# Head pieces by narrow products, and smoother batch edges, in a twelve-block kernel

**Trace summary.** One profiled execution on the slowest core, in us unless ns is written; L12 is line 12 of the kernel. 1 busy time (PEld: TensorE's weight loads), 2 busy tenths in 40 slices (PEclk: granted clock), 3 DMA queues, 4 the chain that ended last, 5 costly groups with the idle time before them and its releaser, 6 DMA issues.

```text
span 1304.6 us, 12999 instructions
## 1 busy us (share of the span) xinstructions
PE 1125.1 (86%) x4766; PEld 639.2 (49%) x4766; DVE 615.9 (47%) x1049; ACT 425.2 (33%) x586; POOL 312.4 (24%) x93
## 2 busy tenths in 40 slices
PE   6996779966999967774969999999999999998558
PEld 4664335734666624543846444544454445445434
DVE  3886763244688842224442433443444444332345
ACT  3664404314555540331225332223223232232011
POOL 0000000000000000000001666646645663665000
PEclk9998799967799975885889999999989998998569
DMA  8100000030000020041000000000000000000100
GB/s 353 72 1 1 0 1 1 1 129 1 1 1 1 1 97 0 1 168 74 1 1 1 21 20 17 17 16 17 20 13 17 20 20 12 17 20 1 70 1 9
DMA packets 21366, 40.15 MB, mean 31 GB/s; under 512 B 2496, under 2 KB 18880, under 8 KB 19648
## 3 DMA queue, kind: packets, MB, share of 16 engines
q1 hardware_dynamic: 21312, 39.41, 8.1%
HBM read 39.14 MB, written 0.26 MB: 30 GB/s over the span
## 4 chain that ended last, share of the span: by engine, by line
PE 52%; DVE 6%; ACT 5%; issue 1%; POOL 1%; POOLq 0%; DVEq 0%
PE PSUM L1928 16%; PE PSUM L1932 16%; PE PSUM L1478 1%; PE PSUM L2038 1%; PE PSUM L1957 1%; PE PSUM L1963 1%; PE PSUM L1513 1%; PE PSUM L1842 1%; ACT ARENA L682 1%; PE PSUM L1898 1%; ACT ARENA L597 1%; PE PSUM L1428 1%; POOL RSTD L366 1%; PE PSUM L1976 1%; PE PSUM L2052 1%
## 5 line engine op out<-in xcount | busy, mean ns | idle before, releaser
L422 POOL TENSOR_TENSOR ARENA<-ARENA 128x2048 f32<-128x2048 f32 x64 | 288.7, 4511 | 196.3 <-ACT ARENA L682 196.3
L1287 DVE TENSOR_TENSOR ARENA<-PSUM,RK 128x512 f32<-128x512 f32 x256 | 175.4, 690 | 272.6 <-PE PSUM L1928 271.0
L1928 PE MATMUL PSUM<-ARENA,CK 128*128 128x512 f32 x512 | 258.4, 608 | 5.1 <-DVE ARENA L1287 4.3
L1932 PE MATMUL PSUM<-ARENA,CK 128*128 128x512 f32 x512 | 254.0, 599 | 5.8 <-ACT ARENA L704 3.7
L682 ACT ACTIVATE ARENA<-ARENA,CK 128x2048 f32<-128x2048 f32 x64 | 128.2, 2002 | 350.0 <-DVE ARENA L1287 350.0
L1932 PEld LDWEIGHTS PSUM<-ARENA,CK 128*128 128x128 f32 x512 | 97.4, 191 | 132.3 <-issue 112.3
L1928 PEld LDWEIGHTS PSUM<-ARENA,CK 128*128 128x128 f32 x512 | 97.9, 195 | 127.7 <-issue 98.4
L366 POOL TENSOR_TENSOR RSTD<-VE,MHALF 128x4 f32<-128x4 f32 x15 | 15.1, 1009 | 542.4 <-DVE VE L750 542.4
L1446 PE MATMUL PSUM<-WK,CT 128*128 128x512 f32 x256 | 124.1, 607 | 0.0
L452 ACT ACTIVATE SQ<-PSUM 128x512 f32<-128x512 f32 x128 | 76.2, 597 | 67.3 <-PE PSUM L1446 59.5
L771 DVE TENSOR_REDUCE RK<-SQ 128x8 f32<-128x512 f32 x128 | 84.8, 682 | 14.1 <-ACT SQ L452 12.0
(11 more groups left out here) (386 smaller groups left out, 1403.5 us busy)
## 6 DMA issues: line engine op xcount, KB each, us to landing
CT<-in_ctxT SPq DMA_DIRECT2D x4, 1024.0 KB, 9.7
CK<-in_l0f_experts SPq DMA_DIRECT2D x1, 4096.0 KB, 22.6
CK<-in_ctxk SPq DMA_DIRECT2D x1, 4096.0 KB, 12.2
ARENA<-in_l2f_experts SPq DMA_DIRECT2D x2, 2048.0 KB, 8.5
CK<-in_ctxT SPq DMA_DIRECT2D x64, 64.0 KB, 1.8
CK<-in_ctxr SPq DMA_DIRECT2D x64, 64.0 KB, 1.9
ARENA<-in_l2f_experts SPq DMA_DIRECT2D x1, 3072.0 KB, 14.3
WB<-in_wb SPq DMA_DIRECT2D x1, 2802.5 KB, 11.1
```

The source lines that it names most:

```text
L422: nc.gpsimd.tensor_tensor(LS[b % 2], LS[b % 2], PR[:, k % 2, :], ALU.add)\
L1287: ve.tensor_tensor(PR[:, k % 2, c * 512:(c + 1) * 512].rearrange("p (j n) -> p j n", j=4), PSUM[:, c % 2, :].rearrange("p (j n) -> p j n", ...
L1928: mm(bank(c % 2), CTT[:, k, :], qpb[:, b, c * 512:(c + 1) * 512], start=True, stop=True)\
L1932: return mm(bank(4 + c), CKT[:, k, :], PR[:, k % 2, c * 512:(c + 1) * 512], start=first, stop=final, skip_group_check=True)
```

**Starting point.**

| | before |
|---|---|
| median of 3 runs | 1304.03 us (1300.39 to 1306.56) |
| the profiled execution's own time | 1306.4 us |
| its span in the trace | 1304.6 us |
| TensorE busy | 1125.1 us (86%) |
| VectorE busy | 615.9 us (47%) |
| ScalarE busy | 425.2 us (33%) |
| GpSimd busy | 312.4 us (24%) |
| mean granted TensorE clock | 0.894 of full speed |
| idle before the score products of the cross attention (L1928) | 5.1 us |
| idle before its gathering products (L1932) | 5.8 us |

**Computes.**

```python
x_proj = x @ Wqkv + bqkv                                  # L1_attn
q = x_proj[:, :, :C].reshape(B, 16, T, 8)                 # head h: tokens 8h..8h+7, all channels
k = x_proj[:, :, C:2 * C].reshape(B, 16, T, 8)
v = x_proj[:, :, 2 * C:].reshape(B, 16, T, 8)
att = softmax(where(causal, q @ k.T / sqrt(8), -inf))
y = (att @ v).transpose(0, 2, 1, 3).reshape(B, T, C) @ Wproj + bproj

k = concatenate([null_k, ctx @ Wk]); v = concatenate([null_v, ctx @ Wv])   # L3_xattn, 2048 keys
q = l2norm(q) * q_scale; k = l2norm(k) * k_scale          # 16 heads of 64
out = layer_norm((softmax(q @ k.T * 8) @ v) @ Wout) * g_out

att = softmax(where(causal, q @ k.T / sqrt(128), -inf))   # L3_attn, one head
out = layer_norm(att @ v + v) @ Wfc + bfc
```

**Modification.** Head pieces of the causal attention: twelve "fills" each make four groups of four narrow products (32 weight columns, one column group for each residue of the head number) and replace the rows, the transposes of pieces and their evictions. V's fills are turned back by 16 full transposes. Pieces of heads now lie on four row groups, and scores are issued for two heads at a time, alternating between row groups. The exponential takes the negated maximum as its bias and accumulates its own sum, so VectorE's subtraction and sum go; it is four instructions of 128 columns in place of one of 512. The score scale moves to VectorE. The third block's attention uses the same core.

In the cross attention the sums of a batch are made by four products of 32 columns on column groups, copied by ScalarE and turned by four transposes, in place of 16 products with one column. The copy of the gathered values is split by bank between ScalarE and VectorE, each bank as soon as it is complete. The null scores of all batches are made ahead of the tiles.

```diff
-        def piece(x, a):
-            return x[0:HD, a * P:(a + 1) * P]
+        QA = ARENA[:, 0:2048]
+        KA = ARENA[:, 8192:10240]
+        VA = ARENA[:, 2048:4096]
...
+        KEPT_BY = [("fill_kept_act", f) if f < 4 or 8 <= f < 11 else ("fill_kept_dve", f) for f in range(FILLS)]
+
+        def fill_bank(f):
+            return 1 + f % 6
+
+        def fill_into(x, f):
+
+            part = x.rearrange("p (c j) -> p j c", j=H)
+            return part[:, 4 * (f % 4):4 * (f % 4) + 4, :]
+
+        def piece(x, h, b):
+            r, u = 32 * (h % 4), 4 * b + h // 4
+            return x[r:r + HD, u * P:(u + 1) * P]
...
-            def core_act(groups, scale, norms_from=None):
+            def core_act(groups, norms_from=None):
+                def probs(g):
+                    nc.scalar.wait_ge(sem("scores_shifted"), AC.due("scores_shifted"))
+                    for j in range(4):
+                        one = SX[:, g % 2, j * P:(j + 1) * P]
+                        last = act(one, one, ACT.Exp, bias=MX[:, g % 2, j:j + 1], accum_out=L_SUM[:, 4 * g + j:4 * g + j + 1])
+                    last.then_inc(sem("probs"), AC.sends("probs"))
+
+                probs(0)
+                if groups > 1:
+                    probs(1)
                 for g in range(groups):
-                    nc.scalar.wait_ge(sem("scores_shifted"), AC.due("scores_shifted"))
-                    act(SX[:, g % 2, :], SX[:, g % 2, :], ACT.Exp, scale=scale).then_inc(sem("probs"), AC.sends("probs"))
                     if norms_from is not None:
                         key_norms_act(norms_from + 4 * g, 2)
                     nc.scalar.wait_ge(sem("probs_turned"), AC.due("probs_turned"))
...
                     act(PT[:, g % 2, :], bank(3 + g % 2), ACT.Copy).then_inc(sem("pt_ready"), AC.sends("pt_ready"))
                     if norms_from is not None:
                         key_norms_act(norms_from + 4 * g + 2, 2)
+                    if g + 2 < groups:
+                        probs(g + 2)
...
+            act(HT[:, :].rearrange("p (r u t) -> p r u t", r=4, u=16),
+                bank(0).rearrange("p (u r t) -> p r u t", u=16, r=4), ACT.Copy)\
+                .then_inc(sem("turned_kept"), AC.sends("turned_kept"))
+            for f in range(4):
+                nc.scalar.wait_ge(sem("fill"), f + 1)
+                act(fill_into(VA, f), bank4(fill_bank(f)), ACT.Copy).then_inc(sem("fill_kept_act"), AC.sends("fill_kept_act"))
+            for f in range(8, 11):
+                nc.scalar.wait_ge(sem("fill"), f + 1)
+                for j in range(4):
+                    at = 4 * (f % 4) + j
+                    last = act(fill_into(KA, f)[:, j, :], PSUM[:, fill_bank(f), j * P:(j + 1) * P], ACT.Identity,
+                               bias=w("l1a_bk")[:, at:at + 1])
+                last.then_inc(sem("fill_kept_act"), AC.sends("fill_kept_act"))
+            core_act(16, norms_from=64)
...
+            def keep_sums():
+
+                nc.scalar.wait_ge(sem("l3x_l"), AC.due("l3x_l", n=2, lag=1))
+                act(HT[:, :], bank(SUM_BANK), ACT.Copy).then_inc(sem("l3x_l_rows"), AC.sends("l3x_l_rows"))
+
+            def keep_z(c):
+
+                act(ZS[:, c * 512:(c + 1) * 512], bank(4 + c), ACT.Copy).then_inc(sem("l3x_z_kept"), AC.sends("l3x_z_kept"))
+
             probs(0)
             for b in range(B):
+                if b:
+                    keep_sums()
                 for k in range(1, DEEP):
                     probs(k)
...
+                for c in range(2):
+                    nc.scalar.wait_ge(sem("l3x_z"), AC.due("l3x_z"))
+                    keep_z(c)
+                AC.due("l3x_z")
                 if b + 1 < B:
                     probs(0)
-                nc.scalar.wait_ge(sem("l3x_gathered"), AC.due("l3x_gathered", n=KEY_TILES))
-                act(ZS, PSUM[:, 4:8, :].rearrange("p c n -> p (c n)"), ACT.Copy).then_inc(sem("l3x_z_kept"), AC.sends("l3x_z_kept"))
...
-                        ve.tensor_tensor(sx, s, over(causal, 4), ALU.add).then_inc(sem("dve_step"), DV.sends("dve_step"))
-                        nc.vector.wait_ge(sem("dve_step"), DV.sent("dve_step"))
-                        ve.tensor_reduce(MX[:, g % 2, :], sx, AX.X, ALU.max).then_inc(sem("dve_step"), DV.sends("dve_step"))
-                        nc.vector.wait_ge(sem("dve_step"), DV.sent("dve_step"))
-                        ve.tensor_tensor(sx, sx, each(MX[:, g % 2, :], P), ALU.subtract)\
-                            .then_inc(sem("scores_shifted"), DV.sends("scores_shifted"))
...
-                def total(g):
-                    nc.vector.wait_ge(sem("probs"), DV.due("probs"))
-                    sx = SX[:, g % 2, :].rearrange("p (j n) -> p j n", j=4)
-                    ve.tensor_reduce(L_SUM[:, 4 * g:4 * g + 4], sx, AX.X, ALU.add)\
-                        .then_inc(sem("probs_totalled"), DV.sends("probs_totalled"))
+                    ve.scalar_tensor_tensor(out=sx, in0=s, scalar=scale, in1=over(causal, 4), op0=ALU.mult, op1=ALU.add)\
+                        .then_inc(sem("dve_step"), DV.sends("dve_step"))
+                    nc.vector.wait_ge(sem("dve_step"), DV.sent("dve_step"))
+                    ve.tensor_reduce(MX[:, g % 2, :], sx, AX.X, ALU.max, negate=True)\
+                        .then_inc(sem("scores_shifted"), DV.sends("scores_shifted"))
...
                 shift(0)
+                if groups > 1:
+                    shift(1)
                 for g in range(groups):
-                    if g + 1 < groups:
-                        shift(g + 1)
-                    total(g)
                     if norms_from is not None:
-                        key_norms_dve(norms_from + 4 * g, 4)
-                nc.vector.wait_ge(sem("probs_totalled"), DV.sent("probs_totalled"))
+                        key_norms_dve(norms_from + 4 * g, 2)
+                    if g + 2 < groups:
+                        shift(g + 2)
+                    if norms_from is not None:
+                        key_norms_dve(norms_from + 4 * g + 2, 2)
+                nc.vector.wait_ge(sem("probs"), DV.due("probs", n=groups))
...
+            def keep_fill(f, x, bias):
+                nc.vector.wait_ge(sem("fill"), f + 1)
+                ve.tensor_tensor(fill_into(x, f), bank4(fill_bank(f)), each(w(bias)[:, 4 * (f % 4):4 * (f % 4) + 4], P), ALU.add)\
+                    .then_inc(sem("fill_kept_dve"), DV.sends("fill_kept_dve"))
+
+            for f in range(4, 8):
+                keep_fill(f, QA, "l1a_bq")
+            for k in range(4):
+                nc.vector.wait_ge(sem("v_rows"), DV.due("v_rows"))
+                ve.tensor_tensor(VS[:, k * P:(k + 1) * P].rearrange("p (u e) -> p u e", e=HD),
+                                 bank(7 * (k % 2)).rearrange("p (u w) -> p u w", w=32)[:, :, 0:HD],
+                                 over(w("l1a_bv"), 16), ALU.add).then_inc(sem("v_kept"), DV.sends("v_kept"))
+            keep_fill(11, KA, "l1a_bk")
+            core_dve(16, w("causal"), HD ** -0.5, norms_from=64)
...
+            def keep_z(b):
+                nc.vector.wait_ge(sem("l3x_z"), DV.due("l3x_z", n=3))
+                ve.tensor_copy(ZS[:, 1024:1536], bank(6)).then_inc(sem("l3x_dve_kept"), DV.sends("l3x_dve_kept"))
+                nc.vector.wait_ge(sem("l3x_gathered"), KEY_TILES * (b + 1))
+                ve.tensor_copy(ZS[:, 1536:2048], bank(7)).then_inc(sem("l3x_dve_kept"), DV.sends("l3x_dve_kept"))
...
-                nc.vector.wait_ge(sem("l3x_l"), DV.due("l3x_l"))
-                ve.tensor_tensor(ln, PSUM[:, 2, 0:H], PN[:, b * H:(b + 1) * H], ALU.add)\
-                    .then_inc(sem("l3x_l_kept"), DV.sends("l3x_l_kept"))
-                nc.vector.wait_ge(sem("l3x_l_kept"), DV.sent("l3x_l_kept"))
+                nc.vector.wait_ge(sem("l3x_l"), DV.due("l3x_l", n=2))
+                sums = bank(SUM_BANK if b < B - 1 else 1).rearrange("p (i c w) -> p c i w", i=4, w=32)[:, :, :, 0]
+                ve.tensor_tensor(ln.rearrange("p (c i) -> p c i", c=4), sums,
+                                 PN[:, b * H:(b + 1) * H].rearrange("p (c i) -> p c i", c=4), ALU.add)\
+                    .then_inc(sem("l3x_dve_kept"), DV.sends("l3x_dve_kept"))
+                nc.vector.wait_ge(sem("l3x_dve_kept"), DV.sent("l3x_dve_kept"))
...
             for b in range(B):
+                null_scores(b)
+            for b in range(B):
                 for k in range(DEEP):
                     scale(b, k, k)
-                    if b and k == 1:
+                    if b and k == 0:
+                        keep_z(b - 1)
+                    if b and k == 2:
                         finish_sums(b - 1)
-                    if b and k == 2:
+                    if b and k == 3:
                         finish_values()
-                    if k == 3:
-                        null_scores(b)
...
-                def scores(g):
-                    due = PE.due("scores_shifted", lag=2)
+
+                def scores(first):
```

(127 more changed lines are left out.)

28 lines of the change are left out of this document (6 added, 22 removed).

**Forecast.** TensorE, carrying the chain of waits, was taken as the bound. Savings of 21 us in the preparation, 8.5 us in the loop and 19 us in the cross attention, 48 us in all, took 1304 to 1256 us, range 1243 to 1271 us.

**Outcome.** New time over old: 0.9634, so faster.

The changed kernel takes 1255.08 us (median of 4 runs, 1254.52 to 1256.31) against 1302.39 us for the kernel before on the same chip (4 runs): ratio 0.9634, 95% interval 0.9606 to 0.9662. The profiled execution took 1256.31 us, its span is 1254.3 us. The two traces differ by 50.3 us, more than the 47.3 us between these medians, because the profiled execution before (1306.4 us) was one of the longer ones.

The account below looks back on a forecast made before the run.

Parts of the forecast that it names:

- Preparation: Before the causal attention's scores: 38.8 us of products and transposes become 18 us in the new form, 21 us saved.
- the 192 products: In preparing the causal attention: products onto 32-column groups take 11.0 us, from 64 such in 3.67 us.
- the low clock at the start: In preparing the causal attention: the low clock of the first microseconds adds some 4 us.
- Loop: Causal attention over 16 heads: 5.95 us a group becomes 5.4 us, TensorE stays the limit, 8.5 us saved.
- The four small exponentials: In the causal attention's loop: ScalarE gains about 0.5 us a group and stays near 4.1 us.
- Cross attention: Later cross attention: cheaper sums, a shorter end, fewer stalls at the edges and a better clock save 19 us.
- Products for the sums: Cross attention: each batch's sums fall from 3.63 us to about 1.3 us on TensorE, 7 us over three.
- Clock at the edges: Cross attention's batch edges: the clock, which dips behind stalls, gives back perhaps 2 us more.
- Waits at the edges: Cross attention: of about 8 us of stalls, earlier null scores and split copies give back 6 us.
- The end: End of the cross attention: cheaper sums, and the copy of the results leaves the path, 4 us saved.
- The split copies: Cross attention's edges: splitting the copies, together with earlier null scores, gives back 6 us of about 8 us of stalls.
- The early null scores: Cross attention's edges: making null scores earlier, together with split copies, gives back 6 us of about 8 us of stalls.

**Why the prediction was right, and where its parts were not.**

The forecast was 1256 us, 48 us less than before; 1255.08 us were measured. The main cause of the outcome is that TensorE, which carries the chain, got work in a denser form. The preparation of the head pieces fell from 38.8 to 17.2 us; with its narrow products issued in line on one column group it took 30.9 us and the kernel 1267.9 us. The cross attention fell by 25.6 us; put back whole, it brought the kernel to 1279.86 us. The total was closer than its terms.

- **Preparation, 18 us forecast, 17.2 us measured.** The mechanism is concurrency of column groups: 16 products take 1.08 us when neighbours lie on different groups and 2.46 us in line, which accounts for 13.7 us of the 21.6 us saved. The Trainium skill, "TensorE: Matmul & The Clock Gate", Part 3: Packing small matmuls, says that tiles of the array at different positions work at the same time; these two numbers agree with it. Inside the sum, misses cancelled: the 192 products, priced at 11.0 us after a like group in the first block, took 12.2 us at the pace of the later ones, the 16 transposes 2.3 us instead of 1.8 us, and the low clock at the start cost 1.3 us instead of 4 us (the first 128 products took 9.4 us, where the later ones take 1.0 us for 16).
- **Loop, 8.5 us forecast, 6.9 us measured.** The steady time of 5.41 us a group came out exactly as read from the first block's loop of the same form, and TensorE stayed the limit. The term that was off is the loop's first microseconds: four records of key products took 3.68 us at the low clock instead of 1.98 us, and the mean granted clock was 0.98 instead of 1.00. Of the 0.54 us a group, the alternation of row groups gives 0.27 us: with the scores of two heads in line a group took 5.68 us. The other half goes with issuing eight scores in one burst and not in two of four. The four small exponentials cost ScalarE about 0.39 us each, 1.54 us in place of 0.62 us, so 0.9 us more and not the 0.5 us forecast; being off the path, this cost nothing.
- **Cross attention, 19 us forecast, 25.6 us measured: the term that was mis-sized.** Products for the sums: 7 us forecast, 7.1 us measured, but by two misses that cancel, as the sums at the second and third edge had taken 4.26 and 4.18 us and not 3.63 us, and the new form takes 1.67 us and not 1.3 us. Clock at the edges: 2 us forecast, about 8 us measured. Waits at the edges: 6 us forecast, 3.7 us measured, as the output product now waits 1.46 us an edge. The end: 4 us forecast, 6.2 us measured, of which 4.8 us are the path to the values products and 1.2 us those products at a better clock.
- **The clock was laid to the wrong cause.** The forecast called the dips of the granted clock at the batch edges a sequel of the standstills. With the sums put back to 16 one-column products alone, the clock fell to 0.74, 0.86 and 0.86 in stretches of 12 us at the edges, through which TensorE was busy, and the kernel took 1268.98 us. In the changed kernel, which keeps standstills of 1.46 us an edge, the clock stayed at 1.00. So the one-column products bring the dips, and the standstills of 1.2 to 1.5 us are not needed for them.
- **The split copies give back nothing.** They were counted among the gains. With the gathered values copied whole by ScalarE again and nothing else altered, the kernel took 1251.48 us: TensorE waited 0.25 us for the copy, as the sums, moved ahead of the next gathering, already fill that wait.
- **The early null scores were worth more than a part of 6 us.** Put back behind the fourth tile alone, they cost 1271.95 - 1255.08 = 16.9 us: VectorE's product starts 0.25 us behind GpSimd's addition and takes 5.42 us instead of 1.22 us, and TensorE stood still for 13.1 us at the three edges. In the kernel before the same product at that place had ended before GpSimd began, so this is the price in the changed order, not a gain over before. The Trainium skill, "SBUF — State Buffer", Who interferes with whom, says that a VectorE instruction with two inputs in SBUF contends with a GpSimd instruction that reads SBUF, and that the later one blocks; the trace agrees, as the product ended 1.09 us behind GpSimd's addition.
- **Unforeseen losses.** The blocks between the loop and the cross attention, the third block's attention and the last block grew by 1.2, 1.2 and 1.9 us: right behind the loop the turning of its result took 1.11 us instead of 0.66 us, and in the last block a group of eight records took 2.08 us instead of 1.16 us, at the low clock. These 4.3 us and the loop's shortfall of 1.6 us offset most of the 6.6 us by which the cross attention was underrated. The nearness of the total is partly luck.

**What to carry to other kernels.**

Price a narrow or short product from a group of the same shape and the same order of groups in the same trace: with neighbours on different column groups it was 2.3 times cheaper than in line. Put a long row of products with one moving column into another form even if TensorE is busy through it, as the price is paid by the wide products behind it. Before moving a VectorE instruction with two SBUF inputs into a stretch in which GpSimd works on SBUF, look where GpSimd's instructions start: here a product that started 0.25 us behind one took 4.2 us longer.

**What the hardware showed that was not expected.**

- 3.6 to 4.0 us of one-column products were followed by slower products (at the three edges 3.76, 2.62 and 2.79 us for four wide records instead of 1.88 us), with TensorE busy for all of the stretch. Behind 3.68 us of 64-column products in the changed kernel four such records took 1.94 us, and the clock stayed at 1.00. Standstills of 1.46 us an edge were followed by no fall; behind standstills of up to 4.63 us the clock did fall, to 0.72 in a stretch of 12 us.
- A VectorE product of 128 x 1024 took 5.42 us behind the start of GpSimd's addition and 1.22 us without it. In the kernel before, another of the kind that started later in an addition took 1.98 us. The first ended 1.09 us and the second 1.08 us behind the addition's end. A VectorE instruction of the same size with one input in PSUM took 1.22 us in the midst of an addition.
- Sixteen products of 32 columns in line took 2.46 us, 2.3 times their 1.08 us on four column groups, and not four times.
- The kernel with scores in line ran between 1257.51 and 1270.77 us with the same instructions, where the changed kernel spread by 1.8 us. Its fastest run had a mean granted clock of 0.901 and the other three 0.889 to 0.892, so the spread goes with the clock; what moves the clock from run to run was not shown.
